# Non-zero indicator made on VectorE from the transposed adjacency's PSUM bank, with new orders and banks

## What was changed

`hT` moves from GpSimd to VectorE and is made graph by graph (four instructions a group, 128x128 each) out of the PSUM bank of `at` instead of from `aT`. It is released by ScalarE's copy of that bank (a new semaphore `hi_made["at"]`, on which `ax`, `am` and `hbc` now wait too), and the bank is free once VectorE has read it; its next user waits for that. ScalarE's copy to `aT` waits for `amT` and `hbc` at the first graph of a group only, and no longer for `hT`. All lists of stages and all banks are new: among other things `sc0.2`, `sc1.2`, `pt.0`, `mp.3` run one group earlier, and `ecnt` stands near the middle of VectorE's list instead of near its end. The lists of ScalarE and of the DMA queue, and those of the first and last group, are left out below.

```diff
--- before.py
+++ after.py
 ORDER_TEXT = {
     "pe": """
-        at.0+:2 at.1+:5 v2.2:6 at.2+:4 at.3+:3 mp.3:1 ax.0+:7 ax.1+:2 pt.0:5 sc1.2:3 sc0.2:0 h0.0+:7 ax.2+:4
-        cx.0:2 ax.3+:6 h0.1+:3 wo.0:7 h0.2+:2 pt.1:0 h0.3+:3 sc1.3:4 sc0.3:6 cx.1:2 x1t.0+:0 v2.3:1 amx.0+:7
-        tx.0:5 wo.1:3 amx.1+:4 x1t.1+:7 pt.2:1 xg.0+:3 h1.0:0 cx.2:5 xg.1+:6 amx.2+:3 x1t.2+:1 wo.2:4
-        amx.3+:3 x1t.3+:0 xg.2+:5 tx.1:1 pt.3:3 xg.3+:7 h1.1:1 wt.0+:3 cx.3:2 v1.0+:7 v1.1+:6 pb.0+:1 wo.3:4
-        tx.2:3 v1.2+:1 v1.3+:7 mn.0:2 h1.2:6 mn.1:0 y.0:5 tx.3:2 x2t.0+:6 x2t.1+:0 y.1:4 x2t.2+:1 x2t.3+:3
-        h1.3:2 q0.0+:6 k0.0+:5 q1.0+:0 k1.0+:7 mn.2:5 mn.3:1 sc1.0+:2 sc0.0+:6 y.2:4 y.3:5 mp.0+:1 mp.1+:2
-        mp.2+:0 v2.0+:7 sc1.1+:3 sc0.1+:5 v2.1+:0
+        cx.0:2 at.0+:4 v2.2:1 ax.0+:0 at.1+:3 at.2+:5 wo.0:7 at.3+:6 ax.1+:1 ax.2+:0 h0.0+:2 pt.1:3 h0.1+:5
+        sc1.3:6 sc0.3:1 cx.1:4 h0.2+:0 ax.3+:5 v2.3:6 tx.0:3 wo.1:2 x1t.0+:6 amx.0+:1 h0.3+:5 h1.0:0
+        x1t.1+:7 pt.2:3 amx.1+:2 xg.0+:5 x1t.2+:6 amx.2+:0 cx.2:4 xg.1+:3 amx.3+:7 x1t.3+:0 xg.2+:1 pt.3:5
+        xg.3+:4 wo.2:0 cx.3:3 tx.1:2 wt.0+:0 v1.0+:7 wo.3:3 v1.1+:6 pb.0+:5 v1.2+:4 mn.0:0 v1.3+:3 tx.2:2
+        h1.1:7 x2t.0+:6 h1.2:1 tx.3:2 x2t.1+:0 y.0:7 x2t.2+:4 x2t.3+:6 h1.3:5 q0.0+:3 k1.0+:2 q1.0+:1
+        k0.0+:5 mn.1:3 mp.0+:0 sc0.0+:1 sc1.0+:5 mn.2:7 y.1:4 mp.1+:1 mn.3:3 sc0.1+:6 sc1.1+:4 y.2:2 v2.0+:6
+        y.3:7 sc1.2+:2 sc0.2+:0 pt.0+:4 v2.1+:7 mp.2+:6 mp.3+:3
     """,
...
     "dve": """
-        zmax0.1 zmax1.1 asum.0+ ax_lo.0+ z1.2 ax_lo.1+ z0.2 zmax1.2 h0.0+ zrcp.1 cx_lo.0 ax_lo.2+
-        ln0_stats.0+ zmax0.2 ln0_aggr.0+ h0.1+ ax_lo.3+ wo.0 ln2_stats.0 ln2_aggr.0 h0.2+ ln0_stats.1+
-        ln0_stats.2+ ln0_aggr.1+ z1.3 z0.3 zrcp.2 h0.3+ cx_lo.1 zmax0.3 ln0_aggr.2+ x1t_lo.0+ tx_lo.0 wo.1
-        ln0_stats.3+ drcp.0 ln0_aggr.3+ ln2_stats.1 zmax1.3 ln2_aggr.1 xg.0+ x1t_lo.1+ h1.0 zrcp.3 cx_lo.2
-        xg.1+ x1t_lo.2+ wo.2 ln2_stats.2 x1t_lo.3+ ln3_stats.0 ln2_aggr.2 tx_lo.1 xg.2+ ln3_aggr.0 xg.3+
-        wmax.0+ h1.1 wnorm.0+ cx_lo.3 ln3_stats.1 pcol.0+ v1.0+ ln3_aggr.1 ln1_stats.0+ wo.3 ln2_stats.3
-        v1.1+ ln1_aggr.0+ tx_lo.2 ln2_aggr.3 ln1_stats.1+ v1.2+ v1.3+ ln1_aggr.1+ ln1_stats.2+ ln1_aggr.2+
-        mn_lo.0 h1.2 ln1_stats.3+ ln1_aggr.3+ mn_lo.1 ln3_stats.2 x2t_lo.0+ ln3_aggr.2 tx_lo.3 x2t_lo.1+
-        x2t_lo.2+ x2t_lo.3+ y.0 ln4_stats.0 h1.3 y.1 ln4_aggr.0 ln3_stats.3 ln4_stats.1 ln3_aggr.3
-        ln4_aggr.1 ecnt.0+ mn_lo.2 z1.0+ mn_lo.3 zmax1.0+ y.2 z0.0+ ln4_stats.2 zmax0.0+ ln4_aggr.2 y.3
-        ln4_stats.3 ln4_aggr.3 z0.1+ zrcp.0+ z1.1+
+        asum.0+ cx_lo.0 zmax0.2 zmax1.2 ax_lo.0+ hT.0+ wo.0 hT.1+ hT.2+ hT.3+ ax_lo.1+ ln2_stats.0
+        ln2_aggr.0 h0.0+ drcp.0 ln0_stats.0+ h0.1+ ax_lo.2+ ln0_aggr.0+ z1.3 z0.3 ln0_stats.1+ h0.2+
+        ln0_aggr.1+ cx_lo.1 zmax0.3 zrcp.2 ax_lo.3+ tx_lo.0 ln0_stats.2+ ln0_aggr.2+ wo.1 zmax1.3
+        ln2_stats.1 ln2_aggr.1 h0.3+ ln0_stats.3+ x1t_lo.0+ ln0_aggr.3+ h1.0 zrcp.3 x1t_lo.1+ x1t_lo.2+
+        xg.0+ cx_lo.2 xg.1+ ecnt.0+ x1t_lo.3+ ln3_stats.0 ln3_aggr.0 xg.2+ xg.3+ wo.2 ln2_stats.2 cx_lo.3
+        wmax.0+ tx_lo.1 ln2_aggr.2 wnorm.0+ wo.3 ln2_stats.3 pcol.0+ ln2_aggr.3 v1.0+ v1.1+ ln1_stats.0+
+        ln1_aggr.0+ v1.2+ ln1_stats.1+ ln1_stats.2+ ln1_aggr.1+ ln1_aggr.2+ v1.3+ tx_lo.2 ln1_stats.3+ h1.1
+        ln1_aggr.3+ mn_lo.0 ln3_stats.1 tx_lo.3 x2t_lo.0+ x2t_lo.1+ x2t_lo.2+ x2t_lo.3+ h1.2 h1.3 ln3_aggr.1
+        y.0 ln3_stats.2 ln3_stats.3 ln3_aggr.2 ln3_aggr.3 ln4_stats.0 ln4_aggr.0 mn_lo.1 z0.0+ z1.0+
+        zmax0.0+ mn_lo.2 y.1 ln4_stats.1 zmax1.0+ ln4_aggr.1 z0.1+ mn_lo.3 zmax0.1+ zrcp.0+ z1.1+ y.2
+        zmax1.1+ ln4_stats.2 ln4_aggr.2 y.3 ln4_stats.3 ln4_aggr.3 z1.2+ z0.2+ zrcp.1+
     """,
     "pool": """
-        mask.0+ xb.0+ xb.1+ dmax.0 x2c.2 am.0+ xb.2+ probs.1 xb.3+ ln0_root.0+ ln2_root.0 ln0_root.1+
-        probs.2 x2c.3 ln0_root.2+ dinv.0 ln0_root.3+ ln2_root.1 probs.3 c3.0 wm.0+ ln2_root.2 x3b.0
-        ln3_root.0 ln3_root.1 ln1_root.0+ ln2_root.3 ln1_root.1+ ln1_root.2+ ln1_root.3+ ln3_root.2 x3b.1
-        ln4_root.0 ln3_root.3 hT.0+ ln4_root.1 x2c.0+ hb.0+ x2c.1+ x3b.2 x3b.3 ln4_root.2 ln4_root.3
-        probs.0+
+        xb.0+ probs.1 xb.1+ xb.2+ mask.0+ dmax.0 am.0+ xb.3+ ln2_root.0 ln0_root.0+ dinv.0 ln0_root.1+
+        probs.2 ln0_root.2+ ln2_root.1 ln0_root.3+ probs.3 c3.0 wm.0+ ln3_root.0 ln2_root.2 ln2_root.3
+        ln1_root.0+ ln1_root.1+ ln1_root.2+ ln1_root.3+ x2c.0+ x2c.1+ x3b.0 hb.0+ x3b.1 ln3_root.1 x3b.2
+        ln3_root.2 x2c.2+ ln4_root.0 ln3_root.3 x3b.3 ln4_root.1 x2c.3+ probs.0+ ln4_root.2 ln4_root.3
     """,
...
-SPLIT = ("ax", "x1t", "x2t", "cx", "tx", "mn", "turn", "gram")
-FOLLOWS = {"at": ("ax",), "ax": ("h0",), "h0": ("x1t", "amx"), "x1t": ("xg", "v1"), "amx": ("wt",), "xg": ("wt",),
+SPLIT = ("at", "ax", "x1t", "x2t", "cx", "tx", "mn", "turn", "gram")
+FOLLOWS = {"at": ("mp",), "ax": ("h0",), "h0": ("x1t", "amx"), "x1t": ("xg", "v1"), "amx": ("wt",), "xg": ("wt",),
            "wt": ("pb",), "pb": ("x2t",), "v1": ("x2t",), "x2t": ("v2", "q0", "q1", "k0", "k1"),
            "q0": ("sc0", "sc1"), "q1": ("sc0", "sc1"), "k0": ("sc0", "sc1"), "k1": ("sc0", "sc1"),
            "v2": ("cx",), "mp": ("tx", "mn"), "sc0": ("pt",), "sc1": ("pt",), "pt": ("cx",), "cx": ("wo",),
@@ -283,8 +281,8 @@
         hold_loaded = [sem(f"hold_loaded{g}") for g in range(G)]
         xb_made, wm_made, p_bias_made, p_exp_made, p_rcp_made = (sem(n) for n in (
             "xb_made", "wm_made", "p_bias_made", "p_exp_made", "p_rcp_made"))
-        hT_made, col_made, cnt_made, ercp_made, hb_made = (sem(n) for n in (
-            "hT_made", "col_made", "cnt_made", "ercp_made", "hb_made"))
+        col_made, cnt_made, ercp_made, hb_made = (sem(n) for n in (
+            "col_made", "cnt_made", "ercp_made", "hb_made"))
         dsum_made, dmax_made, dpos_made, drcp_made, dhalf_made, dinv_made, dcnt_made, c3_half, c3_made = (sem(n) for n in (
             "dsum_made", "dmax_made", "dpos_made", "drcp_made", "dhalf_made", "dinv_made", "dcnt_made", "c3_half", "c3_made"))
         x2c_made, x3b_made = sem("x2c_made"), sem("x3b_made")
@@ -490,7 +488,7 @@
                     next(group["next"], None)
 
             def ax(a, g, o):
-                need(read["at"], a, g)
+                need(hi_made["at"], a, g)
                 for c in range(C):
                     room(C - c)
                     m = pe.matmul(o[:, c * P:(c + 1) * P], x_in[:, g, c * P:(c + 1) * P], aT[:, g, :], start=True, stop=True)
@@ -751,9 +749,9 @@
 
             def aT_free(q, g):
                 after(act, made["ax"], before(q, g, G))
-                after(act, amT_made, q)
-                after(act, hT_made, q)
-                after(act, col_made, q)
+                if g == 0:
+                    after(act, amT_made, q)
+                    after(act, col_made, q)
 
             def mp_free(q, g):
                 after(act, made["tx"], before(q, g, G))
@@ -771,7 +769,7 @@
                                accum_out=w_stat[0:G, 1:2]).then_inc(p_exp_made, 1)
 
             def hbc(q, g, o):
-                act.wait_ge(read["at"], nth(q, G - 1))
+                act.wait_ge(hi_made["at"], nth(q, G - 1))
                 after(act, made["mp"], q * G)
                 act.copy(hb[:, :, P:P + 1], aT[:, :, 0:1]).then_inc(col_made, 1)
 
@@ -909,7 +907,7 @@
 
             def am(q, g):
                 pool.wait_ge(mask_made, q + 1)
-                pool.wait_ge(read["at"], nth(q, G - 1))
+                pool.wait_ge(hi_made["at"], nth(q, G - 1))
                 after(pool, made["amx"], q * G)
                 pool.tensor_tensor(amT[:, :, :], aT[:, :, :], mask[:, :].unsqueeze(2).to_broadcast([P, G, P]), ALU.mult)\
                     .then_inc(amT_made, 1)
@@ -920,15 +918,7 @@
                 after(pool, made["wt"], q)
                 pool.tensor_tensor(wm[:, :], w[:, :], mask[:, :], ALU.mult).then_inc(wm_made, 1)
 
-            def hT_(q, g):
-                pool.wait_ge(set_ident, 1)
-                pool.wait_ge(read["at"], nth(q, G - 1))
-                after(pool, made["mp"], q * G)
-                after(pool, cnt_made, q)
-                pool.tensor_scalar(hT[:, :, 0:P], aT[:, :, :], 0.0, 0.0, ALU.is_equal, ALU.is_equal).then_inc(hT_made, 1)
             def hb_(q, g):
-                pool.wait_ge(hT_made, q + 1)
                 pool.wait_ge(ercp_made, q + 1)
                 after(pool, made["mp"], q * G)
                 pool.tensor_tensor(hb[:, :, 0:P], hT[:, :, 0:P], e_rcp[:, :].unsqueeze(2).to_broadcast([P, G, P]), ALU.mult)\
@@ -991,7 +981,7 @@
                     pool.wait_ge(read["c2"], 1)
 
             stages = {"rep": rep, "half": half, "xb": xb_, "x2c": x2c_, "probs": probs, "x3b": x3b_, "mask": mask_, "am": am,
-                      "wm": wm_, "hT": hT_, "hb": hb_, "dmax": dmax, "dinv": dinv, "c3": c3_}
+                      "wm": wm_, "hb": hb_, "dmax": dmax, "dinv": dinv, "c3": c3_}
```

(92 more changed lines are left out.)

5 lines of the change are left out of this document (3 added, 2 removed).

## What the kernel has to compute

```python
def hypergraph_conv(x, adj, W, b):
    H = (adj != 0).astype(x.dtype)
    w = adj.reshape(N, -1)[:, :C]                     # adj's first row
    xw = einsum('ncd,hd->nch', x, W)
    Dn = einsum('nce,ne->nc', H, w); Dn = where(Dn > 0, 1 / Dn, 0)
    Be = H.sum(axis=1);              Be = where(Be > 0, 1 / Be, 0)
    m = Be[:, :, None] * einsum('nce,nch->neh', H, xw)
    return Dn[:, :, None] * einsum('nce,neh->nch', H, m) + b

x = layernorm(x + (adj @ (x @ W0 + b0)) / adj.sum(-1))          # layer 0: at, ax, h0
x = layernorm(x + softmax(q . (adj @ k) * scale) * v)            # layer 1: x1t, amx, xg, wt, pb, v1
x = layernorm(x + attention(x, scores * (adj + adj)))            # layer 2: x2t, q, k, v2, sc, pt, cx, wo
h = layer_norm(relu(hypergraph_conv(x, adj, W1, b1)), gamma, beta)
x = layernorm(x + hypergraph_conv(h, adj, W2, b2) + x)           # layer 3: mp, tx, h1, mn, y
```

## Baseline

| | before |
|---|---|
| time, median of 3 runs | 1825.22 us (1825.14 to 1826.91) |
| the profiled execution's own time | 1824.28 us |
| its span | 1822.6 us |
| TensorE busy (matmul) | 1771.0 us, 97% |
| TensorE weight loads | 1569.1 us, 86% |
| VectorE busy | 1416.4 us, 78% |
| ScalarE busy | 1443.2 us, 79% |
| GpSimd busy | 1442.6 us, 79% |
| DMA | 35 GB/s on average |
| chain that ended last | TensorE 62%, GpSimd 13%, issue 9%, VectorE 8%, ScalarE 5% |

### Profiler output for the unedited kernel

The page is one execution under the profiler, slowest core; times in us unless marked ns, Lnnn a source line. Parts: engine busy times, 40 slices in busy tenths (PEclk is TensorE's granted clock), DMA queues, the critical chain, the costliest instruction groups (busy, mean ns, idle before and its releaser), DMA issues.

```text
span 1822.6 us, 52146 instructions
## 1 busy us (share of the span) xinstructions
PE 1771.0 (97%) x15358; PEld 1569.1 (86%) x15358; DVE 1416.4 (78%) x3910; ACT 1443.2 (79%) x4463; POOL 1442.6 (79%) x2857
## 2 busy tenths in 40 slices
...
DMA packets 93590, 62.94 MB, mean 35 GB/s; under 512 B 8430, under 2 KB 92924, under 8 KB 93564
## 3 DMA queue, kind: packets, MB, share of 16 engines
...
...
## 4 chain that ended last, share of the span: by engine, by line
PE 62%; POOL 13%; issue 9%; DVE 8%; ACT 5%; ACTq 1%; SPq 1%; DMA 0%; POOLq 0%; DVEq 0%
PE ps L512 32%; PE ps L585 6%; PE ps L593 4%; PE ps L606 3%; POOL hT L928 3%; PE ps L617 3%; PE ps L528 3%; PE ps L576 3%; POOL ln_rs L882 3%; PE ps L496 3%; DVE z L1111 2%; ACT z L781 2%; PE ps L523 2%; POOL c L966 2%; POOL hb L934 2%
## 5 line engine op out<-in xcount | busy, mean ns | idle before, releaser
L781 ACT ACTIVATE z<-z,z_max 128x128 f32<-128x128 f32 x1024 | 401.0, 403 | 53.2 <-DVE z_max L1122 50.0
L882 POOL TENSOR_TENSOR ln_rs<-ln_ve,minus_half 128x1 f32<-128x1 f32 x640 | 352.6, 551 | 50.2
L902 POOL TENSOR_TENSOR z<-z,z_rcp 128x1024 f32<-128x1024 f32 x128 | 242.9, 1897 | 26.6 <-DVE z_rcp L1129 26.6
L885 POOL TENSOR_SCALAR ln_nm<-ln_mv,ln_rs 128x1 f32<-128x1 f32 x640 | 169.3, 264 | 109.8 <-POOL ln_rs L882 109.8
L880 POOL TENSOR_TENSOR ln_ve<-ln_mv,eps_col 128x1 f32<-128x1 f32 x640 | 121.8, 190 | 160.0 <-DVE ln_mv L1035 157.7
L1111 DVE SCALAR_TENSOR_TENSOR z<-ps,a_hold 128x512 f32<-128x512 f32 x256 | 171.1, 679 | 52.0 <-PE ps L576 48.7
L512 PE MATMUL ps<-w2T,mnT 128*128 128x256 f32 x1536 | 208.1, 287 | 0.0
L512 PE MATMUL ps<-w1T,txT 128*128 128x512 f32 x768 | 203.4, 400 | 0.9 <-DVE txT L1045 0.9
L781 ACT ACTIVATION_READ_ACCUMULATOR z<-z,z_max 128x1 f32 x1024 | 204.4, 200 | 0.0
L512 PEld LDWEIGHTS ps<-w2T,mnT 128*128 128x128 f32 x1536 | 188.8, 188 | 5.6 <-DVE mnT L1045 0.2
L1122 DVE TENSOR_REDUCE z_max<-z 128x4 f32<-128x512 f32 x256 | 169.5, 673 | 0.1
...
## 6 DMA issues: line engine op xcount, KB each, us to landing
x_in<-in_x_dram SPq DMA_DIRECT2D x128, 128.0 KB, 2.2
a_hold<-in_adj_dram SPq DMA_DIRECT2D x128, 128.0 KB, 2.2
out_dram<-y_out SPq DMA_DIRECT2D x128, 128.0 KB, 1.7
a_in<-in_adj_dram SPq DMA_DIRECT2D x128, 64.0 KB, 1.9
...
```

The costliest lines, as they stand in the source:

```text
L781: m = act.activation(z[:, g % 2, h, :], z[:, g % 2, h, :], ACT.Exp, bias=z_max[:, g % 2, h:h + 1], accum_out=z_sum[:, g % 2, h:h + 1])
L882: pool.tensor_tensor(rs[n][:, g:g + 1], ve[n][:, g:g + 1], minus_half[:, :], ALU.pow).then_inc(root_made[n], 1)
L885: pool.tensor_scalar(nm[n][:, g:g + 1], mv[n][:, g, 0:1], rs[n][:, g:g + 1], -1.0, ALU.mult, ALU.mult).then_inc(shift_made[n], 1)
L902: pool.tensor_tensor(zg, zg, z_rcp[:, g % 2, :].unsqueeze(2).to_broadcast([P, HEADS, P]), ALU.mult)\
```

## Forecast, written ahead of the run

The prediction took TensorE to bound the kernel, with only its waits to win: 18 us of about 43 us in the steady part, start and end nearly unchanged. So 1825 - 18 = 1807 us, range 1780 to 1832.

## Timing with the edit

Change in run time: -2.6%.

| | before | after |
|---|---|---|
| time, median | 1825.18 us | 1777.61 us (1777.09 to 1778.86, 4 runs) |
| ratio to before | | 0.9741, 95% interval 0.9726 to 0.9756 |
| span of the profiled execution | 1822.6 us | 1775.3 us |

A forecast was written before the change was run, and what follows sets the result against it.

The forecast's parts named there:

- The bound: TensorE bounds the kernel: in 500 us of the steady part it is busy for 492.15 us, more than the other engines.
- The place: Late in GpSimd's group: the change takes away 1.96 us a group where layer-norm roots and score inputs queue behind.
- the share: TensorE's waits in the steady part: a bit under half of those 43 us is won, taken as 18 us.
- That ceiling: TensorE in the steady part: better feeding can win at most nearly 1.4 us a group, about 43 us in all.
- the modelled matmul ends: TensorE waits hidden there: estimated 0.5 us a group, from a score stage of 0.91 us against about 0.7 unhindered.
- VectorE has the room: VectorE gets four small PSUM reads, 0.25 us each, 1.0 us a group, and has about 12 us a group of room.
- Start and end: First and last groups, with 8.7 and 11 us of TensorE idle: expected to change by a few microseconds at most.
- The way to the other side: Transposed adjacency's bank held until VectorE reads it, other waits before TensorE: half a microsecond more a group, 1841 us; slower 0.21.

## Review

### Why the prediction missed

The main cause: the change takes 1.96 us a group out of GpSimd's in-order list, and the new lists are fast only without it. With a second, unread indicator put back on GpSimd in the changed kernel, the time rose from 1777.6 to 1820.4 us. But the move earns this only together with the new lists and banks (medians in us; the early slot is right behind the masked adjacency, the late one behind the layer-norm roots of layer 1 or later):

| | old lists and banks | new lists and banks |
|---|---|---|
| indicator on GpSimd | 1825.2 (late slot, the kernel before), 1844.5 (early slot) | 1819.4 (early slot), 1822.8 (late slot) |
| indicator on VectorE out of the PSUM bank | 1824.6 | 1777.6 |
| indicator on VectorE from ScalarE's copy | 1807.2 | not run |

- The bound was read rightly: TensorE paces the kernel, and the gain is waits that it lost, since its 15358 matmuls are unchanged.
- The place was read rightly too: GpSimd's indicator stood in the chain of waits late in the group. The prediction named the layer-norm roots and the score inputs as what queues behind it. What cost time in the old lists was `x3b`, the sum to which layer 3's result is added: GpSimd made it behind the indicator, VectorE stood 0.58 us a group for it, and the scores, the exponentials and the copies of the transposed adjacency followed. With only the move made, read from ScalarE's copy, that wait is gone and the first `ax` of a group (the products with the transposed adjacency) starts 0.78 us earlier. VectorE's much longer wait for the indicator itself, 3.1 us at the count, was worth next to nothing: without it VectorE stood 3.3 us for ScalarE at its next large instruction.
- The step that failed is the share: the prediction put the most that better feeding can win at 1.4 us a group and took "a bit under half" of it, 18 us, with no row for the half. The steady part won 41.2 us over 31 groups, 1.33 us a group and 1.35 once settled, nearly all of the supposed ceiling. Nor is it one share of one pool: the move without the new lists won at most 17.4 us, the new lists without the move 6 us, and both together 47.6.
- That ceiling was itself mis-sized. It put 0.5 us of waiting a group behind the modelled matmul ends, from the score stage alone. TensorE's shown idle time fell only from 0.87 us a group to (500 - 495.17) / 500 x 54.31 = 0.52 us, so 1.0 us of the 1.35 came from waits that the profile counts as busy. The stage `ax` alone fell from 2.43 to 1.68 us a group, counted from each stage's start to the next one's; a look from start to start over all stages would have shown that stretch. This part belongs to the new lists and banks: with them alone `ax` took 1.72 us, with the move alone 2.43 or more. And the changed kernel still has 0.52 us of shown idle time a group, so it is no floor either.
- "VectorE has the room" held: the four reads took 0.28 us each, 1.1 us a group where 1.0 was estimated.
- Start and end gave 2.7 and 3.4 us, 6.1 together, where a few microseconds were allowed. With the new lists alone the end was already as short (1819.0 - 1748.94 = 70.1 us from the transpose `wt` of the last group, as against 73.46 before and 70.08 after), so that part belongs to the lists.
- The way to the other side, a bank that stays taken until VectorE has read it, is real. The prediction priced it at half a microsecond a group, 1841 us, which lies outside its own range; with the move in the old lists TensorE stood 0.96 us a group for it at `ax`, which cancelled the gain; read from ScalarE's copy instead, the same move won 17.4 us. In the new plan the bank of `at.0` goes to `cx.1` and that of `at.1` to `pt.1`, both several stages later, and TensorE shows no wait for the indicator in the steady part.
- GpSimd was 79% busy over the span before and 78% after, and was still the engine that could not take 1.95 us more. The Trainium skill, "Perfetto Trace Analysis", Identifying the Most-Contended Engine, calls occupancy a fair measure of how close GpSimd is to its roofline, and warns against TensorE's matmul busy share as such a measure. The traces agree with the second half (2.5% more matmuls in 500 us at 0.6% more busy time); on the first the measurement decides: at 78% one dead instruction a group cost 42.8 us.

Open: the new lists and the new banks were not run apart from each other, nor the copy as source in the new lists. Which of the two lets the move pay in full is therefore not shown, nor which single bank or place makes `ax`, `h1`, `mp` and `h0` shorter.
